# The fourth edge pass of a graph network: the root of the layer norm moved from GpSimd, tile by tile, to VectorE and ScalarE, four tiles at once

## The chip, the cores and the metric
One core of a Trainium2 chip runs the whole program. The metric is the device time of one execution in microseconds (us), the median of several runs; the profile is taken of one further execution.

## The reference, cut to what matters
Four graph layers are applied to `x` (50000 nodes, 128 channels) with 25000 edges `src -> dst`, sorted by `dst`. Each takes `h = relu(layernorm(x))` and adds the layer's output to `x`. The third layer (`L2` in the names) is the one at hand:

```python
h = silu(concat(x[row], x[col]) @ wm1 + bm1)
messages = h @ wm2 + bm2
aggr = segment_sum(messages, row)
u = silu(concat(x, aggr) @ wu1 + bu1)
y = x + (u @ wu2 + bu2)
yn = (y - mean(y)) * rsqrt(var(y) + EPS)
out = yn * gamma + beta
```

Rows without an edge are finished by a pass over all nodes. Rows that have edges are computed again by a pass over edges, the fourth of five, and written over the node pass's result.

## The kernel before, in words
The program is a chain of stages, each with its own buffers and closed by a barrier. The fourth edge pass (`edges_fourth`) takes the edges in 196 tiles of 128. Each engine runs its own list of steps, `step(i)`; within step i it does, for different tiles, the work of several lags: `s.at(lag, i, b0)` is tile t = i - lag, in ring slot b of 8. The order of the blocks inside a step is written out by hand and is the order of the engine's queue. Engines wait on counting semaphores: `w.done(e, name, n)` until step `name` of tile n is done, `w.freed(e, name, n)` until that of n - 8 is done, so that the slot can be used again (`back` gives another distance); `w.landed` and `w.drained` wait for transfers in and out.

What the lags do before the change:

- Lag 0, GpSimd (POOL): two indirect gathers of 128 rows of 1 KB, `XS` (the row's node) and `XD` (the neighbour), both through L1082.
- Lag 2: TensorE spreads the keys into `krow` (L1099) and transposes both halves of the tile into `hT` (L2154), once the gathers have landed; ScalarE copies it to `HT` (L2106); VectorE builds the masks `same` and `carry` (L1106, L1107).
- Lag 3: `m` on TensorE (L2145, L2146), a Sigmoid `SM` on ScalarE (L2101), `MT` on VectorE (L2077).
- Lag 4: `q` and `QQ`. Lag 5: the sums by segment, `tot`, and ScalarE's copy `totsb` (L1122).
- Lag 6: `u` (L2130, L2131), a Sigmoid `SU` on ScalarE (L2092), `UT` on VectorE (L2066).
- Lag 7: `y` (L2120 to L2123: the bias row, `UT` by `wu2`, `HT` by the identity, which adds x). VectorE: `XB` = x + beta (L2058), mean and variance of `y` (L768, L778). POOL: variance + EPS (L787), then its power of -1/2 (L790), for one tile, a column of 128 numbers.
- Lag 8: VectorE: `YG` = (y - mean) * gamma (L2049) and `XB` += `YG` * root (L2053), at the head of its step; POOL scatters `XB` to the output (L1093), at the head of its own.

So POOL's queue in a step is: scatter, addition of EPS, power, gather `XS`, gather `XD`. VectorE's is: the two instructions of lag 8, then lags 7, 6, 4, 3, 2. ScalarE's: lags 6, 5, 3, 2. TensorE's: lags 7, 6, 5, 4, 3, 2. `w_out` and `rows_out` are weights that an earlier stage (`row_tables`) builds for the node pass: `wu2`, the identity and the bias, each multiplied by a centring matrix (identity minus 1/128), so that a product with them has the mean of each row taken off.

Of the kernel before, what the change touches and what calls it, by code (L numbers as in the profile page):

```python
# [13 lines left out]
P = 128  # L14
F32 = mybir.dt.float32
BF16 = mybir.dt.bfloat16
I32 = mybir.dt.int32
ALU = mybir.AluOpType
ACT = mybir.ActivationFunctionType
AX = mybir.AxisListType  # L20

C = 128
# [3 lines left out]
EPS = 1e-5  # L26
# [1966 lines left out]
def edges_fourth(nc, k):  # L1993
# [3 lines left out]
    with Phase(nc) as ctx:  # L1997
        L = LONG
        sb = lambda name, shape, count=L: [ctx.enter_context(nc.sbuf_tensor(f"e4_{name}{b}", shape, F32))
                                           for b in range(count)]  # L2000
        p = EdgePass(nc, ctx, "e4", k, 1, "hT ht m sm mt q qq u su ut y" + PowerNorm.steps("b") + "xb yg x3", "",
                     "s_in d_in x_out", L)
        w = p.w
        lnB = PowerNorm(nc, ctx, "e4", k, w, 1, p.turn, "x3", "b")
        XS, XD = sb("XS", [P, 2 * C]), sb("XD", [P, 2 * C])
        HT = sb("HT", [C, 2, P])
        SM, MT, QQ, SU, UT = (sb(n, [P, C]) for n in ("SM", "MT", "QQ", "SU", "UT"))
# [11 lines left out]
        @block.gpsimd  # L2019
        def _(pool):  # L2020
            def step(i, b0):
                if at := s.at(8, i, b0):
                    t, b, n = at
                    w.done(pool, "x3", n)
                    p.scatter(pool, k.out, XB[b][:, :], t, b, "x_out")
                if at := s.at(7, i, b0):
                    t, b, n = at
                    lnB.power(pool, b, n)
                if at := s.at(0, i, b0):
                    t, b, n = at  # L2030
                    w.freed(pool, "xb", n)
                    p.gather(pool, XS[b][:, :], k.XH, 0, t, b, "s_in")
                    w.freed(pool, "hT", n)
                    p.gather(pool, XD[b][:, :], k.XH, 1, t, b, "d_in")

            s.each(pool, step, 8)
            w.drain(pool, "x_out", T)

        @block.vector
        def _(dve):  # L2040
            p.start(dve)

            def step(i, b0):
                if at := s.at(8, i, b0):
                    t, b, n = at

                    w.done(dve, "b_rs", n)
                    w.freed(dve, "x3", n)
                    dve.scalar_tensor_tensor(YG[b][:, :], y[b % 2][:, 0:C], lnB.mv[b][:, 0, 0:1], k.spread[:, 2, :],  # L2049
                                             ALU.subtract, ALU.mult).then_inc(w["yg"], 1)  # L2050
                    w.done(dve, "yg", n)
                    w.done(dve, "xb", n)
                    dve.scalar_tensor_tensor(XB[b][:, :], YG[b][:, :], lnB.rs[b][:, 0:1], XB[b][:, :],  # L2053
                                             ALU.mult, ALU.add).then_inc(w["x3"], 1)
                if at := s.at(7, i, b0):
                    t, b, n = at
                    w.drained(dve, "x_out", b, n)
                    dve.tensor_tensor(XB[b][:, :], XS[b][:, 0:C], k.spread[:, 3, :], ALU.add).then_inc(w["xb"], 1)  # L2058
                    w.done(dve, "y", n)
                    lnB.stats(dve, y[b % 2][:, 0:C].rearrange("p (a c) -> p a c", a=1), b, n)  # L2060
                    lnB.mean(dve, b, n)
                if at := s.at(6, i, b0):
                    t, b, n = at
                    w.done(dve, "su", n)
                    w.freed(dve, "y", n)
                    dve.scalar_tensor_tensor(UT[b][:, :], u[:, 0:P], k.bu1_col[:, :], SU[b][:, :], ALU.add, ALU.mult)\  # L2066
                        .then_inc(w["ut"], 1)
                if at := s.at(4, i, b0):
                    t, b, n = at
                    w.done(dve, "q", n)  # L2070
                    w.freed(dve, "tot", n)
                    dve.tensor_tensor(QQ[b][:, :], q[:, 0:C], k.cb[:, :], ALU.add).then_inc(w["qq"], 1)
                if at := s.at(3, i, b0):
                    t, b, n = at
                    w.done(dve, "sm", n)
                    w.freed(dve, "q", n)
                    dve.scalar_tensor_tensor(MT[b][:, :], m[:, 0:P], k.bm1_col[:, :], SM[b][:, :], ALU.add, ALU.mult)\  # L2077
                        .then_inc(w["mt"], 1)
                if at := s.at(2, i, b0):
                    t, b, n = at  # L2080
                    p.masks(dve, [krow, krow], t, b, n)

            s.each(dve, step, 8)

        @block.scalar
        def _(act):
            def step(i, b0):
                if at := s.at(6, i, b0):
                    t, b, n = at
                    w.done(act, "u", n)  # L2090
                    w.freed(act, "ut", n)
                    act.activation(SU[b][:, :], u[:, 0:P], ACT.Sigmoid, bias=k.bu1_col[:, :]).then_inc(w["su"], 1)  # L2092
                if at := s.at(5, i, b0):
                    t, b, n = at
                    w.freed(act, "u", n)
                    p.keep_sums(act, [tot, tot], b, n)
                if at := s.at(3, i, b0):
                    t, b, n = at
                    w.done(act, "m", n)
                    w.freed(act, "mt", n)  # L2100
                    act.activation(SM[b][:, :], m[:, 0:P], ACT.Sigmoid, bias=k.bm1_col[:, :]).then_inc(w["sm"], 1)  # L2101
                if at := s.at(2, i, b0):
                    t, b, n = at
                    w.done(act, "hT", n)
                    w.freed(act, "y", n)
                    act.copy(HT[b][:, :, :].rearrange("c s p -> c (s p)"), hT[:, 0:2 * P]).then_inc(w["ht"], 1)  # L2106

            s.each(act, step, 6)

        @block.tensor  # L2110
        def _(pe):
            pe.wait_ge(p.zeroed, 1)

            def step(i, b0):
                if at := s.at(7, i, b0):
                    t, b, n = at
                    w.done(pe, "ut", n)
                    w.freed(pe, "x3", n, 2)

                    pe.matmul(y[b % 2][:, 0:C], k.ones3[:, :], k.rows3[:, 6, :], start=True, stop=False,  # L2120
                              skip_group_check=True)
                    pe.matmul(y[b % 2][:, 0:C], UT[b][:, :], k.wu2[:, :], start=False, stop=True, skip_group_check=True)
                    pe.matmul(y[b % 2][:, 0:C], HT[b][:, 0, :], k.ident[:, :], start=False, stop=True,  # L2123
                              skip_group_check=True).then_inc(w["y"], 1)
                if at := s.at(6, i, b0):
                    t, b, n = at
                    w.done(pe, "totsb", n)
                    w.freed(pe, "ut", n, 1)

                    pe.matmul(u[:, 0:P], k.wu1a[:, :], HT[b][:, 0, :], start=True, stop=False)  # L2130
                    pe.matmul(u[:, 0:P], p.totsb[b][:, :], k.ident[:, :], start=False, stop=True).then_inc(w["u"], 1)  # L2131
                if at := s.at(5, i, b0):
                    t, b, n = at
                    w.done(pe, "qq", n)
                    p.sums(pe, [tot, tot], [QQ[b][:, :]], b, n)
                if at := s.at(4, i, b0):
                    t, b, n = at
                    w.done(pe, "mt", n)
                    w.freed(pe, "qq", n, 1)
                    pe.matmul(q[:, 0:C], MT[b][:, :], k.wc[:, :], start=True, stop=True).then_inc(w["q"], 1)  # L2140
                if at := s.at(3, i, b0):
                    t, b, n = at
                    w.done(pe, "ht", n)
                    w.freed(pe, "mt", n, 1)
                    pe.matmul(m[:, 0:P], k.wm1a[:, :], HT[b][:, 0, :], start=True, stop=False)  # L2145
                    pe.matmul(m[:, 0:P], k.wm1b[:, :], HT[b][:, 1, :], start=False, stop=True).then_inc(w["m"], 1)  # L2146
                if at := s.at(2, i, b0):
                    t, b, n = at
                    p.spread_keys(pe, [krow, krow], t, b, n, 1)
                    w.landed(pe, "s_in", b, n)  # L2150
                    w.landed(pe, "d_in", b, n)
                    w.freed(pe, "ht", n, 1)
                    for half, rows in enumerate((XS[b], XD[b])):
                        last = pe.transpose(hT[:, half * P:(half + 1) * P], rows[:, C:2 * C], k.ident[:, :])  # L2154
                    last.then_inc(w["hT"], 1)

            s.each(pe, step, 7)


# [254 lines left out]
```

## Time and profile before

| | |
|---|---|
| median of 3 runs | 6086.34 us (6085.5 to 6087.3) |
| the profiled execution | 6087.41 us, of it the span from first to last instruction 6085.6 us |
| mean granted TensorE clock | 0.807 |
| busy over the span | PE 74%, DVE 70%, POOL 66%, ACT 41% |

PE is TensorE's matmul, PEld its weight load, DVE VectorE, ACT ScalarE, POOL GpSimd. The fourth edge pass lies between about 4338 and 5293 us. Shares over the whole span mix stages with different limits, so the rows below are of this pass unless they say otherwise. The granted clock is a share of TensorE's full 2.4 GHz; in a row of a stretch it is a mean.

### The profile page before, as it was taken

To read this page: it belongs to the slowest core of one execution; us is meant where nothing else is said; L and a number is where in the kernel's file an instruction comes from. 1 tells how busy PE (TensorE), PEld (TensorE's weight loads), DVE (VectorE), ACT (ScalarE), POOL (GpSimd) and SP (SyncE) were. 2 spreads that over 40 slices of the span, in tenths; PEclk is the share of its full clock that TensorE was granted. 3 is DMA by queue.
4 is the path that set the end of the run, shared out by engine and by line. 5 is a ranking of instruction groups with operands and counts; after the bars stand their busy time and mean duration, and the time that the engine had idled before them with its cause. 6 is when DMAs were issued, how large, how long until landed. Compare 5 with 4: busy or idle time off the path is not lost. (4 is left out here: it accounts for less than half of the span.)

```text
span 6085.6 us, 105588 instructions
## 1 busy us (share of the span) xinstructions
PE 4481.8 (74%) x22422; PEld 3198.6 (53%) x22422; DVE 4250.0 (70%) x18480; ACT 2478.5 (41%) x6573; POOL 4002.6 (66%) x4813
## 2 busy tenths in 40 slices
PE   7776665499989998998999957777777777666610
PEld 2232222377766666665666645555566666555510
DVE  8877776666655554778999967777555555599920
ACT  0122221377754443333444458888322222244410
POOL 0577777566665554555666637676788888777767
PEclk9999998699975555999999978888888888755555
DMA  0000000366642222663333335555222222122222
GB/s 7 2 1 1 1 1 7 103 220 217 221 129 80 81 80 80 193 193 99 93 94 94 94 113 173 173 173 173 89 67 66 67 66 66 54 77 77 77 80 81
DMA packets 727032, 572.40 MB, mean 94 GB/s; under 512 B 99616, under 2 KB 630804, under 8 KB 726501
## 3 DMA queue, kind: packets, MB, share of 16 engines
q1 hardware_dynamic: 626148, 387.56, 21.0%
q0 software_dynamic: 100352, 179.07, 10.7%
q8 instruction: 173, 2.83, 0.2%
q14 instruction: 359, 2.93, 0.2%
HBM read 284.76 MB, written 295.91 MB: 95 GB/s over the span
## 5 line engine op out<-in xcount | busy, mean ns | idle before, releaser
L1122 ACT COPY e_totsb<-e_tot 128x128 f32<-128x128 f32 x980 | 255.9, 261 | 645.0 <-PE e_tot L1116 630.5
L364 ACT COPY so_base<-so_run 128x392 f32<-128x392 f32 x392 | 190.2, 485 | 803.8 <-PE so_run L322 634.4
L1099 PE MATMUL e_krow<-ident,key 128*128 128x128 f32 x1960 | 493.1, 344 | 28.7 <-DVE e_totsb L1078 28.7
L1116 PE MATMUL e_tot<-e_totsb,e_carry 128*128 128x128 f32 x1960 | 497.8, 347 | 0.0
L318 PE MATMUL so_pick<-so_base,so_lo_t 128*128 128x392 f32 x784 | 381.2, 571 | 133.2 <-DVE so_got L265 129.1
L1082 POOL DMA_INDIRECT e_XX<-out,index x392 | 385.0, 982 | 129.4 <-issue 78.5
L392 POOL DMA_INDIRECT pairs_dram<-so_numbers,so_place x392 | 385.9, 984 | 109.1 <-POOL so_place L388 109.1
L1582 PE MATMUL e_rel<-w_rel,e_HT 128*128 128x512 f32 x784 | 385.1, 614 | 65.0 <-DVE e_PM L1508 65.0
L1099 PEld LDWEIGHTS e_krow<-ident,key 128*128 128x128 f32 x1960 | 410.0, 259 | 29.6 <-DVE e_totsb L1078 29.6
L1116 PEld LDWEIGHTS e_tot<-e_totsb,e_carry 128*128 128x128 f32 x1960 | 412.9, 261 | 0.0
L1107 DVE TENSOR_SCALAR e_carry<-e_krow,key,last 128x128 f32<-128x128 f32 x980 | 394.9, 403 | 0.0
L1115 PE MATMUL e_tot<-e_MSG,e_same 128*128 128x128 f32 x784 | 247.5, 409 | 197.3 <-DVE e_MSG L2252 149.9
L1106 DVE TENSOR_SCALAR e_same<-e_krow,key 128x128 f32<-128x128 f32 x980 | 336.5, 343 | 71.1 <-PE e_krow L1099 70.3
L265 DVE CUSTOM_DVE_ANT_0 so_picked<-so_pick,so_one_hi 128x392 f32<-128x392 f32 x392 | 222.1, 567 | 205.6 <-POOL so_place L388 192.0
L1093 POOL DMA_INDIRECT ox_dram<-e_OX,index x196 | 198.2, 1011 | 228.7 <-DVE e_OX L1498 215.5
L374 POOL DMA_INDIRECT so_numbers<-linked_dram,so_place_i x196 | 193.7, 988 | 235.3 <-DMA linked_dram<-so_linked 172.1
L2049 DVE SCALAR_TENSOR_TENSOR e_YG<-e_y,e_b_mv,spread 128x128 f32<-128x128 f32 x196 | 68.7, 351 | 386.4 <-POOL e_b_rs L790 386.4
L1088 POOL DMA_INDIRECT e_XS<-ox_dram,linked_i x196 | 281.2, 1435 | 78.8 <-issue 59.1
L1082 POOL DMA_INDIRECT e_XD<-in_x,index x196 | 184.7, 942 | 200.3 <-ACT e_HD L1303 185.5
L1088 POOL DMA_INDIRECT e_GS<-g_dram,linked_i x196 | 184.8, 943 | 176.1 <-PE e_tot L1116 142.2
L1115 PE MATMUL e_tot<-e_GS,e_same 128*128 128x128 f32 x784 | 241.8, 401 | 77.6 <-issue 47.6
L1115 PEld LDWEIGHTS e_tot<-e_MSG,e_same 128*128 128x128 f32 x784 | 157.8, 252 | 255.2 <-DVE e_MSG L2252 193.2
(421 smaller groups left out, 15030.6 us busy)
## 6 DMA issues: line engine op xcount, KB each, us to landing
ox_dram<-e_XO SPq DMA_DIRECT2D x196, 128.0 KB
n_X<-in_x SPq DMA_DIRECT2D x97, 256.0 KB
h_dram<-n_H SPq DMA_DIRECT2D x97, 256.0 KB
ox_dram<-n_X SPq DMA_DIRECT2D x97, 256.0 KB, 2.6
g_dram<-n_G SPq DMA_DIRECT2D x97, 256.0 KB, 2.7
ox_dram<-n_O SPq DMA_DIRECT2D x97, 256.0 KB, 3.1
n_O<-ox_dram SPq DMA_DIRECT2D x97, 256.0 KB
n_X<-ox_dram SPq DMA_DIRECT2D x97, 256.0 KB
```

Of the source, the lines that this page charges most:

```text
L265: dve.tensor_tensor_reduce(picked[:, o, :], pick_ps[o][:, 0:HI], one_hi[:, c, o, :], 1.0, 0.0, ALU.mult, ALU.add, got[:, o, :]).then_inc(p ...
L318: pe.matmul(pick_ps[o][:, 0:HI], lo_t[:, c, o, :], base[:, o, :], start=True, stop=False, skip_group_check=True)
L392: pool.indirect_dma_start(k.pairs[o], bass.IndirectOffsetOnAxis(ap=place[q][:, 0:1], axis=0), numbers[o][:, t, :], None).then_inc(put_out[ ...
L1082: pool.indirect_dma_start(tile, None, table, bass.IndirectOffsetOnAxis(ap=self.k.index[:, self.o, t, which:which + 1], axis=0))\
L1088: pool.indirect_dma_start(tile, None, table, bass.IndirectOffsetOnAxis(ap=self.k.linked_i[:, t:t + 1], axis=0))\
L1099: pe.matmul(banks[b % 2][:, 0:P], self.k.key[:, self.o, t + 1:t + 2].to_broadcast([P, P]), self.k.ident[:, :], start=True, stop=True).then ...
L1106: dve.tensor_scalar(self.same[b][:, :], banks[b % 2][:, 0:P], self.k.key[:, self.o, t + 1:t + 2], None, ALU.is_equal)
L1107: dve.tensor_scalar(self.carry[b][:, :], banks[b % 2][:, 0:P], self.k.key[:, self.o, t:t + 1], self.k.last[:, :], ALU.is_equal, ALU.mult). ...
L1115: pe.matmul(banks[b % 2][:, 0:C], self.same[b][:, :], rows, start=i == 0, stop=False)
L1116: pe.matmul(banks[b % 2][:, 0:C], self.carry[b][:, :], self.totsb[(b - 1) % self.L][:, :], start=False, stop=True).then_inc(self.w["tot"], 1)
L1122: act.copy(self.totsb[b][:, :], banks[b % 2][:, 0:C]).then_inc(self.w["totsb"], 1)
L1582: last = pe.matmul(rel[h][:, :], HT[b][:, 0, :], k.w_rel[:, h * 4:h * 4 + 4, :].rearrange("c r d -> c (r d)"), start=True, stop=True)
```

## The change
The inverse deviation is computed for a group of four tiles. Statistics of a tile go into a column of a shared tile `mv` of four; when the fourth is there, VectorE adds EPS to the four variances and takes the reciprocal, at two places of its step, and ScalarE takes the square root (`Sqrt`) at the end of its own. POOL keeps only gathers and scatters. As `y` now comes out of TensorE with its mean taken off (`w_out`, `rows_out`), `YG` is a plain product with gamma and moves to lag 7; it is computed before the root is known and frees `y`'s bank. The last addition (`XB` += `YG` * root) moves from the head of VectorE's step, lag 8, to lag 12, behind `MT`, and the scatter with it to lag 12.

```diff
-        lnB = PowerNorm(nc, ctx, "e4", k, w, 1, p.turn, "x3", "b")
+        quad = lambda name, width: [ctx.enter_context(nc.sbuf_tensor(f"e4_{name}{b}", [P, 4, width], F32)) for b in range(4)]
+        mv, ve, iv, rs = quad("mv", 2), quad("ve", 1), quad("iv", 1), quad("rs", 1)
...
         def _(pool):
             def step(i, b0):
-                if at := s.at(8, i, b0):
+                if at := s.at(12, i, b0):
                     t, b, n = at
                     w.done(pool, "x3", n)
                     p.scatter(pool, k.out, XB[b][:, :], t, b, "x_out")
-                if at := s.at(7, i, b0):
-                    t, b, n = at
-                    lnB.power(pool, b, n)
...
         def _(dve):
-                if at := s.at(8, i, b0):
-                    w.done(dve, "b_rs", n)
-                    w.freed(dve, "x3", n)
-                    dve.scalar_tensor_tensor(YG[b][:, :], y[b % 2][:, 0:C], lnB.mv[b][:, 0, 0:1], k.spread[:, 2, :],
-                                             ALU.subtract, ALU.mult).then_inc(w["yg"], 1)
-                    w.done(dve, "yg", n)
-                    w.done(dve, "xb", n)
-                    dve.scalar_tensor_tensor(XB[b][:, :], YG[b][:, :], lnB.rs[b][:, 0:1], XB[b][:, :],
-                                             ALU.mult, ALU.add).then_inc(w["x3"], 1)
                 if at := s.at(7, i, b0):
...
-                    lnB.stats(dve, y[b % 2][:, 0:C].rearrange("p (a c) -> p a c", a=1), b, n)
-                    lnB.mean(dve, b, n)
+                    dve.bn_stats(six[b][:, :], y[b % 2][:, 0:C]).then_inc(w["six"], 1)
+                    w.freed(dve, "x3", n)
+                    dve.tensor_tensor(YG[b][:, :], y[b % 2][:, 0:C], k.spread[:, 2, :], ALU.mult).then_inc(w["yg"], 1)
+                    w.done(dve, "six", n)
+                    if t >= 16:
+                        dve.wait_ge(quad_ve, t // 4 - 3)
+                    dve.bn_aggr(mv[t // 4 % 4][:, t % 4, :], six[b][:, :]).then_inc(w["mv"], 1)
...
+                if (at := s.at(7, i, b0)) and at[0] % 4 == 3:
+                    dve.tensor_scalar(ve[Q % 4][:, :, 0], mv[Q % 4][:, :, 1], EPS, None, ALU.add).then_inc(quad_ve, 1)
                 if at := s.at(3, i, b0):
...
+                if (at := s.at(7, i, b0)) and at[0] % 4 == 3:
+                    dve.reciprocal(iv[Q % 4][:, :, 0], ve[Q % 4][:, :, 0]).then_inc(quad_iv, 1)
+                if at := s.at(12, i, b0):
+                    t, b, n = at
+                    dve.wait_ge(quad_rs, t // 4 + 1)
+                    w.done(dve, "yg", n)
+                    w.done(dve, "xb", n)
+                    dve.scalar_tensor_tensor(XB[b][:, :], YG[b][:, :], rs[t // 4 % 4][:, t % 4, :], XB[b][:, :],
+                                             ALU.mult, ALU.add).then_inc(w["x3"], 1)
                 if at := s.at(2, i, b0):
...
         def _(act):
+                if (at := s.at(7, i, b0)) and at[0] % 4 == 3:
+                    Q = at[0] // 4
+                    act.wait_ge(quad_iv, Q + 1)
+                    if Q >= 4:
+                        w.done(act, "x3", 4 * (Q - 3))
+                    act.activation(rs[Q % 4][:, :, 0], iv[Q % 4][:, :, 0], ACT.Sqrt).then_inc(quad_rs, 1)
...
         def _(pe):
-                    w.freed(pe, "x3", n, 2)
-                    pe.matmul(y[b % 2][:, 0:C], k.ones3[:, :], k.rows3[:, 6, :], start=True, stop=False,
+                    w.freed(pe, "yg", n, 2)
+                    pe.matmul(y[b % 2][:, 0:C], k.ones3[:, :], k.rows_out[:, 0, :], start=True, stop=False,
                               skip_group_check=True)
-                    pe.matmul(y[b % 2][:, 0:C], UT[b][:, :], k.wu2[:, :], start=False, stop=True, skip_group_check=True)
-                    pe.matmul(y[b % 2][:, 0:C], HT[b][:, 0, :], k.ident[:, :], start=False, stop=True,
+                    pe.matmul(y[b % 2][:, 0:C], UT[b][:, :], k.w_out[:, 0, :], start=False, stop=True, skip_group_check=True)
+                    pe.matmul(y[b % 2][:, 0:C], HT[b][:, 0, :], k.w_out[:, 1, :], start=False, stop=True,
                               skip_group_check=True).then_inc(w["y"], 1)
```

## Rows read from the trace of the kernel before

**Rows 1.** Stretches: us, busy PE, PEld, DVE, ACT, POOL, granted clock, DMA share, GB/s.

```profile
4360.00:5260.00 900.00, 680.76 (x4307) 606.29 (x4305) 486.69 (x1870) 257.25 (x750) 726.67 (x935) 0.84 0.22 66
...
4807.20:4809.60 2.40, 2.40 (x13) 2.40 (x13) 0.77 (x3) 0.37 (x1) 1.81 (x2) 0.53 0.34 101
...
5320.00:5500.00 180.00, 113.83 (x415) 93.49 (x415) 176.62 (x1037) 78.26 (x276) 137.04 (x141) 0.50 0.29 77
```

**Rows 2.** Timeline of POOL over one step: start us, duration us, instruction, idle before.

```profile
4715.64 0.95 POOL L1082 DMA_INDIRECT e_XD<-xh_dram,index  x1 [0.30 <-PE e_hT L2154]
4716.89 1.02 POOL L1093 DMA_INDIRECT out<-e_XB,index  x1 [0.30 <-issue]
4717.93 0.26 POOL L787 TENSOR_SCALAR e_b_ve<-e_b_mv 128x1 f32<-128x1 f32 x1
4718.27 0.57 POOL L790 TENSOR_TENSOR e_b_rs<-e_b_ve,minus_half 128x1 f32<-128x1 f32 x1
4719.04 1.09 POOL L1082 DMA_INDIRECT e_XS<-xh_dram,index  x1 [0.20 <-issue]
```

**Rows 3.** Timeline: POOL's first scatter, and that of step 195, the last with gathers.

```profile
4360.69 1.02 POOL L1093 DMA_INDIRECT out<-e_XB,index  x1 [0.31 <-issue]
...
5261.57 1.02 POOL L1093 DMA_INDIRECT out<-e_XB,index  x1 [0.30 <-issue]
```

**Rows 4.** Waits from 4400 to 5250 us: total, times, longest.

```profile
DVE e_YG L2049 <- POOL e_b_rs L790: 354.0, 177, 2.8
```

**Rows 5.** Timeline of POOL near the pass's start: a gather behind a gather.

```profile
4348.65 0.95 POOL L1082 DMA_INDIRECT e_XS<-xh_dram,index  x1 [0.30 <-issue]
```

**Rows 6.** Timeline of step 7, near the pass's start: TensorE, ScalarE and VectorE.

```profile
4354.91 0.23 PE L2120 MATMUL e_y<-rows,ones 3*128 3x128 bf16 x1
...
4356.26 0.37 ACT L2092 ACTIVATE e_SU<-e_u,bu_col 128x128 f32<-128x128 f32 x1 [0.87 <-PE e_u L2131]
...
4357.38 0.37 ACT L2101 ACTIVATE e_SM<-e_m,bm_col 128x128 f32<-128x128 f32 x1 [0.35 <-PE e_m L2146]
4357.40 0.27 PE L2154 MATMUL e_hT<-ident,e_XS 128*128 128x128 f32 x1
...
4357.72 0.23 PE L2120 MATMUL e_y<-rows,ones 3*128 3x128 bf16 x1
4357.78 0.35 DVE L2077 SCALAR_TENSOR_TENSOR e_MT<-e_m,bm_col,e_SM 128x128 f32<-128x128 f32 x1 [0.55 <-ACT e_SM L2101]
4357.82 0.37 ACT L2106 COPY e_HT<-e_hT 128x256 f32<-128x256 f32 x1
...
4358.05 0.34 DVE L1106 TENSOR_SCALAR e_same<-e_krow,key 128x128 f32<-128x128 f32 x1
```

**Rows 7.** Timeline in the pass's tail: a last addition, and the scatter that waits for it.

```profile
5279.57 0.35 DVE L2053 SCALAR_TENSOR_TENSOR e_XB<-e_YG,e_b_rs,e_XB 128x128 f32<-128x128 f32 x1
5280.73 1.09 POOL L1093 DMA_INDIRECT out<-e_XB,index  x1 [1.58 <-DVE e_b_mv L778]
```

**Rows 8.** Timeline: a gather's issue, and transposes that waited for a gather to land.

```profile
4412.15 0.95 POOL L1082 DMA_INDIRECT e_XD<-xh_dram,index  x1 [0.30 <-DVE e_b_mv L778]
...
4415.23 0.30 PE L2154 MATMUL e_hT<-ident,e_XS 128*128 128x128 f32 x1 [0.16 <-issue]
...
4719.97 0.30 PE L2154 MATMUL e_hT<-ident,e_XS 128*128 128x128 f32 x1 [1.39 <-issue]
```

**Rows 9.** Timeline of ScalarE in the node stage, where two functions alternate.

```profile
4012.63 1.28 ACT L1906 ACT_TABLE_LOAD   x1
4013.93 1.33 ACT L1906 ACTIVATE n_G<-n_G,half_pi 128x512 f32<-128x512 f32 x2
```

**Rows 10.** Instructions by line, whole span: busy us, mean ns, idle before.

```profile
L1167 ACT ACTIVATE e_ln_rs<-e_ln_iv 128x2 f32<-128x2 f32 (+1 forms) x588 | 114.9, 195 | 15.9 <-DVE e_ln_iv L1162 15.8
```

**Rows 11.** Timeline of a step at the lower clock: its first matmul and its Sigmoid.

```profile
4806.99 0.22 PE L2120 MATMUL e_y<-rows,ones 3*128 3x128 bf16 x1 [1.83 <-DVE e_UT L2066]
...
4811.09 0.37 ACT L2101 ACTIVATE e_SM<-e_m,bm_col 128x128 f32<-128x128 f32 x1 [0.79 <-PE e_m L2146]
```

More of the change, by code:

```diff
@@ L2000, in edges_fourth @@
                                            for b in range(count)]
-        p = EdgePass(nc, ctx, "e4", k, 1, "hT ht m sm mt q qq u su ut y" + PowerNorm.steps("b") + "xb yg x3", "",
+        p = EdgePass(nc, ctx, "e4", k, 1, "hT ht m sm mt q qq u su ut y six mv xb yg x3", "",
                      "s_in d_in x_out", L)
         w = p.w
-        lnB = PowerNorm(nc, ctx, "e4", k, w, 1, p.turn, "x3", "b")
+        quad = lambda name, width: [ctx.enter_context(nc.sbuf_tensor(f"e4_{name}{b}", [P, 4, width], F32)) for b in range(4)]
+        mv, ve, iv, rs = quad("mv", 2), quad("ve", 1), quad("iv", 1), quad("rs", 1)
+        quad_ve, quad_iv, quad_rs = (ctx.semaphore("e4_" + n) for n in ("quad_ve", "quad_iv", "quad_rs"))
+        six = sb("six", [P, 6])
         XS, XD = sb("XS", [P, 2 * C]), sb("XD", [P, 2 * C])
@@ L2034, in step @@
                     p.gather(pool, XD[b][:, :], k.XH, 1, t, b, "d_in")
-            s.each(pool, step, 8)
+            s.each(pool, step, 12)
             w.drain(pool, "x_out", T)
@@ L2043, in step @@
             def step(i, b0):
-                if at := s.at(8, i, b0):
-                    t, b, n = at
-                    w.done(dve, "b_rs", n)
-                    w.freed(dve, "x3", n)
-                    dve.scalar_tensor_tensor(YG[b][:, :], y[b % 2][:, 0:C], lnB.mv[b][:, 0, 0:1], k.spread[:, 2, :],
-                                             ALU.subtract, ALU.mult).then_inc(w["yg"], 1)
-                    w.done(dve, "yg", n)
-                    w.done(dve, "xb", n)
-                    dve.scalar_tensor_tensor(XB[b][:, :], YG[b][:, :], lnB.rs[b][:, 0:1], XB[b][:, :],
-                                             ALU.mult, ALU.add).then_inc(w["x3"], 1)
                 if at := s.at(7, i, b0):
@@ L2059, in step @@
                     w.done(dve, "y", n)
-                    lnB.stats(dve, y[b % 2][:, 0:C].rearrange("p (a c) -> p a c", a=1), b, n)
-                    lnB.mean(dve, b, n)
+                    w.freed(dve, "mv", n)
+                    dve.bn_stats(six[b][:, :], y[b % 2][:, 0:C]).then_inc(w["six"], 1)
[5 more added lines that the diff above has]
+                    dve.bn_aggr(mv[t // 4 % 4][:, t % 4, :], six[b][:, :]).then_inc(w["mv"], 1)
                 if at := s.at(6, i, b0):
@@ L2072, in step @@
                     dve.tensor_tensor(QQ[b][:, :], q[:, 0:C], k.cb[:, :], ALU.add).then_inc(w["qq"], 1)
+                if (at := s.at(7, i, b0)) and at[0] % 4 == 3:
+                    t, b, n = at
+                    Q = t // 4
+                    w.done(dve, "mv", n)
+                    if Q >= 4:
+                        dve.wait_ge(quad_iv, Q - 3)
+                    dve.tensor_scalar(ve[Q % 4][:, :, 0], mv[Q % 4][:, :, 1], EPS, None, ALU.add).then_inc(quad_ve, 1)
                 if at := s.at(3, i, b0):
@@ L2078, in step @@
                         .then_inc(w["mt"], 1)
+                if (at := s.at(7, i, b0)) and at[0] % 4 == 3:
+                    t, b, n = at
+                    Q = t // 4
+                    dve.wait_ge(quad_ve, Q + 1)
+                    if Q >= 4:
+                        dve.wait_ge(quad_rs, Q - 3)
+                    dve.reciprocal(iv[Q % 4][:, :, 0], ve[Q % 4][:, :, 0]).then_inc(quad_iv, 1)
+                if at := s.at(12, i, b0):
+                    t, b, n = at
+                    dve.wait_ge(quad_rs, t // 4 + 1)
[3 more added lines that the diff above has]
+                                             ALU.mult, ALU.add).then_inc(w["x3"], 1)
                 if at := s.at(2, i, b0):
@@ L2081, in step @@
                     p.masks(dve, [krow, krow], t, b, n)
-            s.each(dve, step, 8)
+            s.each(dve, step, 12)
         @block.scalar
@@ L2106, in step @@
                     act.copy(HT[b][:, :, :].rearrange("c s p -> c (s p)"), hT[:, 0:2 * P]).then_inc(w["ht"], 1)
-            s.each(act, step, 6)
+                if (at := s.at(7, i, b0)) and at[0] % 4 == 3:
+                    Q = at[0] // 4
+                    act.wait_ge(quad_iv, Q + 1)
+                    if Q >= 4:
+                        w.done(act, "x3", 4 * (Q - 3))
+                    act.activation(rs[Q % 4][:, :, 0], iv[Q % 4][:, :, 0], ACT.Sqrt).then_inc(quad_rs, 1)
+            s.each(act, step, 7)
         @block.tensor
```

## The prediction
> **What bounds the kernel now.** I read the windows view first, because the change touches only the fourth edge pass: it runs there from about 4338 to 5293 us, one tile a step. In its steady stretch GpSimd (POOL) is busy for 726.67 of 900 us, TensorE for 681, VectorE for 487 and ScalarE for 257 [rows 1]. Busy time alone doesn't name the bound, so next comes POOL's timeline: gather XD, scatter, the addition of EPS, the power, gather XS, with 0.30 us or less between any two of them and nothing waited for [rows 2]. POOL is full. Its first and its last steady scatter are 4360.69 and 5261.57, 187 steps apart [rows 3]: 900.88 / 187 = 4.817 us a step. The waits then show the other engines standing behind it: VectorE waits 354.0 us, 177 times, for the root that POOL computes [rows 4]. So what POOL sheds is gained, until another loop is as long.
>
> **What POOL sheds.** Scatter start to next XS start is 4719.04 - 4716.89 = 2.15 us [rows 2]; with the addition (0.26) and power (0.57) gone it is the scatter and one gap, 1.02 + 0.30 = 1.32. XS took 1.09 right behind the power [rows 2], but 0.95 behind another gather, with a gap of 0.30 [rows 5]; XD keeps 0.95 + 0.30. A step of POOL: 1.32 + 1.25 + 1.25 = 3.82 us, 1.00 under today's.
>
> **The new loop.** Before, the scatter's tile was finished at the head of VectorE's step. Now its last addition comes behind `MT`, late in the step, so POOL's scatter and the two gathers queued behind it hang on TensorE's progress in the same step. Let P be the start of a step on TensorE (the `y` matmul). A step at full clock: P = 4354.91, next P 4357.72, so 2.81 long; `SU` starts at P + 1.35, `SM` at P + 2.47, `MT` at P + 2.87, VectorE's next instruction at P + 3.14 [rows 6]. The last addition has the shape it had, 0.35 [rows 7], so it ends at P + 3.49 (in one step of four the reciprocal, over four columns, stands ahead of it: between nothing and the 0.27 from `MT` to its neighbour; left out). Where POOL really has to wait for that addition, the scatter starts 0.81 late: 5280.73 - (5279.57 + 0.35) [rows 7]. From its start to the end of XD are 1.32 + 1.25 + 0.95 = 3.52. Then the gather must land: `hT` had waited for it when it started 4415.23 - 4413.10 = 2.13 after XD's end, and elsewhere 4719.97 - 4716.59 = 3.38 [rows 2, 8]; I take the middle, 2.75. From `hT` to the next P are 0.32 [rows 6]. As tile i is gathered in step i and transposed in step i + 2, all this spans three steps: 3.49 + 0.81 + 3.52 + 2.75 + 0.32 = 10.89 against 3 x 3.82 = 11.46. POOL stays the bound, with a slack of 0.57 us (1.19 to -0.06 over the two landings).
>
> **The Sqrt on ScalarE.** Sigmoid and Sqrt alternate now, and in the node stage a change of function costs a table load of 1.28 us, with the next activation 0.02 behind it [rows 9]; that a plain copy needs none of its own is an assumption (with a load for each, ScalarE's queue alone would grow by another 1.3 us a time, as in the third rival). The Sqrt itself is 0.195 [rows 10]. In one step of four, ScalarE's queue is: copy `HT`, load, Sqrt, load, then `SU` of the next step. With POOL the bound, TensorE waits for the landing, so `HT` starts at the next step's P + 0.10 and ends at P + 0.47 [rows 6]. Then 1.30 + 0.20 + 1.30 brings `SU` to P + 3.27 instead of 1.35, 1.9 late; its 0.37, and `totsb` behind it, bring `SM` to about P + 3.9 instead of 2.47, 1.4 late, and with it `MT` and the last addition. Less the slack: 1.4 - 0.57 = 0.83 in four steps, 0.21 a step (0.05 at the early landing, 0.35 where there is no slack). `UT`, 1.9 late, is due only in the next step. The result of the Sqrt is first used a whole step later, so its own delay costs nothing; with that cover gone it would be the same 1.4.
>
> The load's row is the price I use. The Trainium skill ("ScalarE: Activation LUTs", section "What ACT_TABLE_LOAD costs") adds to each switch a drain of about 1380 ns, 2.66 us in all; this trace shows no such stretch behind the load. By that page `SU` would come another 2.8 us later in each fourth step, and the time would be that of the third rival; by the row it is the sum below.
>
> **TensorE's clock.** The granted clock is 0.84 here [rows 1]; of the levels 2.4 and 1.2 GHz, that is 2 x 0.16 = 0.32 of the time at the lower. There a step's `SM` starts at 4811.09 - 4806.99 = 4.10 instead of 2.47 [rows 11], with 0.53 granted in the stretch [rows 1]: 1.63 late. Before, this fell into TensorE's idle time; now it delays POOL by 1.63 - 0.57 = 1.06. If the share stays 0.32, that is 0.34 a step; if a fuller TensorE keeps the higher level, 0. Nothing here says which, and I take the middle, 0.17. With no slack at all it would be 0.32 x 1.63 = 0.52.
>
> **What costs nothing.** `YG` loses an operand, and two tiny instructions for four tiles are added on VectorE, which is busy 487 of 900 us. The output matmuls keep count and shape (`w_out`, `rows_out` were built already for the node stage). The scatter of a tile is issued in step t + 12, and its `XB` is written again in step t + 15: more than two steps for it to land. The tail behind the last gather has twelve scatters instead of eight. Today each of the eight stands in a chain of two VectorE instructions (0.35 each), the late start (0.81), the scatter (1.02), the addition (0.26) and the power (0.57) [rows 2, 7]: 8 x 3.36 = 27 us. After, seven steps of TensorE at 2.81 and five scatters of 1.32 make 26: taken as nothing.
>
> **The sum.** Steps 8 to 11 now run at TensorE's pace: the scatter of step 12 comes at 4357.72 + 4 x 2.81 + 3.49 + 0.81 = 4373.3, before 4360.69 + 4 x 4.817 = 4380.0 (P of step 8 is 4357.72): 6.7 gained. Then 183 steps to the last gather, each 4.817 before and 3.82 + 0.21 + 0.17 = 4.20 after: 183 x 0.617 = 112.9. Together 119.6. The profiled execution took 6087.41 us, 1.07 over the median of the runs; 6087.4 - 119.6 = 5967.8 there, **5967 us** as a median. 0.2% of it, about 12 us, is what a measurement of this kernel can tell from no change.
>
> **Rivals.**
> 1. *POOL alone sets the pace*: clock whole, stalls inside a larger slack (landings near 2.1). 3.82 to 4.0 a step, 6.7 + 183 x 0.997 = 189 gained at the best: 5897 to 5930. For it: VectorE's and ScalarE's busy time is far from full. Against: slack is shorter than both stalls. Chance 0.23.
> 2. *The new loop is the bound*: late landings, no slack, clock as before. 3.82 + 0.35 + 0.52 = 4.69, 30 gained: 6056; from 4.4 a step on (6003) I count it here. For it: the 3.38 landing and the 0.84 clock. Against: TensorE has less idle time than before. Chance 0.14.
> 3. *A change of table holds ScalarE twice as long as the load*: another 2 x 1.28 late, so (1.4 + 2.56 - 0.57) / 4 = 0.85 a step, 3.82 + 0.85 + 0.17 = 4.84; gain 6.7 - 4.2 = 2.5, 6084: no change, and the edit wouldn't pay. For it: nothing in the rows; against it: the activation that starts 0.02 behind the load [rows 9]. The Trainium skill's drain, in the section named above, would do this. Chance 0.03.
> 4. *TensorE at the lower level throughout*, the one that ends slower. In passes one and five the clock is 0.50 (the fifth: [rows 1]). A step of 2.81 stretched by 4.10 / 2.47 is 4.66 at least, and doubled 5.62; at the middle, 5.14, the time is 183 x 0.32 - 6.7 = 52 more: 6139. It decides once the mean step is above 4.85. Against it: the pass before gives 0.84 with more idle time on TensorE than it will have. Chance 0.05.
>
> **How the numbers follow.** My forecast, 4.0 to 4.4 a step (5930 to 6003), has 0.55; the rivals 0.45. The range takes in rivals 1 and 2: 5895 to 6052, leaving some 0.1 out. Faster by over 0.2%: 0.55 + 0.23 + 0.14 = 0.92. Within: rival 3, 0.03. Slower: 0.05.
>
> **What would show it.** POOL's rows: scatter, XS, XD alone, with gaps of 0.30 in most steps and a longer one ahead of the scatter about once in four. ScalarE: 49 Sqrt and close to 98 loads of 1.28. `SU` late by 1.9 once in four steps. The granted clock at or above 0.84. I am wrong if gaps ahead of the scatter stand in every step (then the loop is the bound), if loads come more than twice in four tiles, or if the clock falls.

## The result, and the profile after

| | before | after |
|---|---|---|
| median of four runs, us | 6086.59 | 5919.63 (5910.4 to 5923.16) |
| the profiled execution, us | 6087.41 | 5910.40 |
| mean granted clock of the span | 0.807 | 0.827 |

The ratio is 0.9724 (95% interval 0.9707 to 0.974): 167 us less. The prediction was 5967 in 5895 to 6052; the time lies in the range, but in the corner of rival 1, not of the forecast. Two later repeats of the changed kernel gave 5918 and 5914. The profiled execution is the fastest of the four, 9 us under their median.

POOL first, over one step (start, duration, instruction, idle before), against [rows 2]:

```profile
4742.95 1.01 POOL L1093 DMA_INDIRECT out<-e_XB,index  x1 [0.30 <-issue]
4744.27 0.97 POOL L1082 DMA_INDIRECT e_XS<-xh_dram,index  x1 [0.30 <-issue]
4745.55 0.95 POOL L1082 DMA_INDIRECT e_XD<-xh_dram,index  x1 [0.30 <-issue]
4746.81 1.01 POOL L1093 DMA_INDIRECT out<-e_XB,index  x1 [0.30 <-issue]
```

Scatter, two gathers, gaps of 0.30, and 4746.81 - 4742.95 = 3.86 us from scatter to scatter: POOL is still full, with three instructions instead of five. Its first scatter and that of step 195, against [rows 3]:

```profile
4373.36 1.03 POOL L1093 DMA_INDIRECT out<-e_XB,index  x1 [4.53 <-DVE e_XB L2094]
...
5085.41 1.01 POOL L1093 DMA_INDIRECT out<-e_XB,index  x1 [0.30 <-issue]
```

That is 712.05 / 183 = 3.891 us a step, where it was 4.817. The sum of the profiled executions closes: 183 x (4.817 - 3.891) = 169.5, and 4380.0 - 4373.4 = 6.6 in the first steps (the prediction had 4373.3 for that scatter), together 176.1 of 177.0.

The stretches of the pass, against [rows 1] (us, busy PE, PEld, DVE, ACT, POOL, granted clock):

```profile
4345.00:5090.00 745.00, 581.09 (x4440) 503.48 (x4438) 476.72 (x2011) 382.32 (x915) 564.96 (x572) 1.00 0.28 82
```

The granted clock is 1.00, that is 2.4 GHz, all through, where it was 0.84 on average. Third, one step of four on ScalarE, with its TensorE step, last addition and scatter:

```profile
4752.62 0.23 PE L2143 MATMUL e_y<-rows_out,ones 3*128 3x128 bf16 x1
...
4752.73 0.37 ACT L2123 COPY e_HT<-e_hT 128x256 f32<-128x256 f32 x1 [1.20 <-PE e_hT L2177]
4753.12 1.28 ACT L2129 ACT_TABLE_LOAD   x1
4754.41 0.20 ACT L2129 ACTIVATE e_rs<-e_iv 128x4 f32<-128x4 f32 x1
4754.63 1.28 ACT L2109 ACT_TABLE_LOAD   x1
4755.93 0.37 ACT L2109 ACTIVATE e_SU<-e_u,bu_col 128x128 f32<-128x128 f32 x1
...
4756.34 0.38 ACT L2118 ACTIVATE e_SM<-e_m,bm_col 128x128 f32<-128x128 f32 x1
...
4757.05 0.34 DVE L2094 SCALAR_TENSOR_TENSOR e_XB<-e_YG,e_rs,e_XB 128x128 f32<-128x128 f32 x1
...
4758.52 1.01 POOL L1093 DMA_INDIRECT out<-e_XB,index  x1 [0.30 <-issue]
```

The stall is there as it was worked out: `SU` starts at P + 3.31 (P = 4752.62; forecast 3.27, undisturbed 1.35), `SM` at P + 3.72 (3.9), the addition ends at P + 4.77 (4.89). But the scatter comes 1.13 us after that end. It needs 0.81 [rows 7] (0.83 in the runs below where it waits), so in this group nothing is lost and 0.3 us are left. Of the 43 scatters behind such a stall, from tile 8 to tile 179, four came late, by 0.6 us together. The groups of ScalarE's loads in the pass (busy us, mean ns):

```profile
L2129 ACT ACT_TABLE_LOAD x49 | 62.9, 1283 | 0.9
L2109 ACT ACT_TABLE_LOAD x48 | 61.6, 1283 | 0.8
```

97 loads, two in each group of four: 124.5 us of ScalarE, nearly all hidden. And the landing of a gather, against [rows 8] (a gather's issue, the transposes that waited for it):

```profile
4753.39 0.95 POOL L1082 DMA_INDIRECT e_XD<-xh_dram,index  x1 [0.30 <-issue]
...
4756.27 0.30 PE L2177 MATMUL e_hT<-ident,e_XS 128*128 128x128 f32 x1 [0.99 <-issue]
```

4756.27 - 4754.34 = 1.93 us. TensorE now waits for a landing in nearly every step, so nearly every landing can be read: over 174 such waits from 4380 to 5070 us the median is 1.90, nine in ten are under 2.21, the longest is 2.78. In the kernel before, the same reading finds 18, with a median of 2.79. Did the landing itself get shorter? The traces tell without any wait, by the last of the 16 semaphore updates of each gather, counted from the end of XD: before, from 4380 to 5250 us, the median is 1.82 us over 180 gathers, and 2.81 over the 21 that TensorE waited for; after, it is 1.81. The usual landing is the same in both kernels; what differs is which of them a wait shows.

### The profile page after: what moved, and what is told of

It is laid out like the page before. It is cut to its first block and busy times, and to the rows that moved or that the text cites. A ratio compares the mean times of both kernels' runs of the same rounds, so it can differ in the third digit from the quotient of the medians.

```text
span 5908.6 us, 104968 instructions
## 1 busy us (share of the span) xinstructions
PE 4354.0 (74%) x22422; PEld 3071.4 (52%) x22422; DVE 4225.5 (72%) x18578; ACT 2598.7 (44%) x6718; POOL 3824.3 (65%) x4421
## 5 line engine op out<-in xcount | busy, mean ns | idle before, releaser
L1099 PE MATMUL e_krow<-ident,key 128*128 128x128 f32 x1960 | 479.2, 335 | 31.7 <-SPq L693 16.9
L1116 PE MATMUL e_tot<-e_totsb,e_carry 128*128 128x128 f32 x1960 | 477.7, 334 | 0.0
L1099 PEld LDWEIGHTS e_krow<-ident,key 128*128 128x128 f32 x1960 | 395.2, 250 | 32.5 <-DVE e_totsb L1078 32.5
L1116 PEld LDWEIGHTS e_tot<-e_totsb,e_carry 128*128 128x128 f32 x1960 | 394.3, 249 | 0.0
L1232 DVE TENSOR_SCALAR e_rs<-e_ln_rs,dinv 128x1 f32<-128x1 f32 x196 | 53.5, 273 | 312.0 <-ACT e_ln_rs L1167 312.0
```

The lines of the kernel that those rows point to most:

```text
L1099: pe.matmul(banks[b % 2][:, 0:P], self.k.key[:, self.o, t + 1:t + 2].to_broadcast([P, P]), self.k.ident[:, :], start=True, stop=True).then ...
L1116: pe.matmul(banks[b % 2][:, 0:C], self.carry[b][:, :], self.totsb[(b - 1) % self.L][:, :], start=False, stop=True).then_inc(self.w["tot"], 1)
```

## The experiments

Times are medians of four to ten runs. The kernel before was run beside each group of experiments (medians from 6086.7 to 6090.6), and ratios are to that.

**e0: the changed kernel again.** No edit.

> The changed kernel itself, once more, beside the experiments. Every theory expects 5910 to 5923 us and, in the fourth edge pass, a scatter every 3.85 to 3.89 us with gaps of 0.30 on GpSimd.

5918.09 us, ratio 0.9718 (0.9702 to 0.9734). Its profile has the first scatter at 4376.71 and a mean step of 3.90: some of the spread between executions of this kernel lies there.

**e1: without the table loads.**

```diff
-                    act.activation(rs[Q % 4][:, :, 0], iv[Q % 4][:, :, 0], ACT.Sqrt).then_inc(quad_rs, 1)
+                    act.copy(rs[Q % 4][:, :, 0], iv[Q % 4][:, :, 0]).then_inc(quad_rs, 1)
```

> ScalarE copies the inverse variance instead of taking its root (the root is left out), so the 97 table loads of the fourth pass go. Theory A (GpSimd's three transfers alone set the pace, the loads lie inside the slack ahead of the scatter): no change, 5910 to 5925 us. Theory B (as predicted: each group of four loses 0.8 us to the loads): 0.21 us a step less, 183 x 0.21 = 38 us less than the changed kernel, about 5880 us.

5911.82 us, ratio 0.9708 (0.9692 to 0.9725): 6 us under e0, and not 38. The changed kernel's own medians lie between 5914 and 5920, so the 6 are not to be told from nothing. The loads cost the pass a few us if anything; theory B, my own sum, falls.

**e2: twice as many loads.**

```diff
                     act.activation(rs[Q % 4][:, :, 0], iv[Q % 4][:, :, 0], ACT.Sqrt).then_inc(quad_rs, 1)
+                    act.activation(extra_a[Q % 4][:, :, 0], iv[Q % 4][:, :, 0], ACT.Sigmoid)
+                    act.activation(extra_b[Q % 4][:, :, 0], iv[Q % 4][:, :, 0], ACT.Sqrt)
```

> Behind each Sqrt a Sigmoid and another Sqrt of four columns into a scratch tile: four table loads a group instead of two, some 3.0 us more of ScalarE in one step of four. Theory A with the slack that the trace of the changed kernel shows: in the step behind a Sqrt the scatter starts 1.13 us after the last addition and needs 0.81, so 0.3 us are left; each group then loses 3.0 - 0.3 = 2.7 us, 46 groups: 124 us more, about 6045 us. Theory C (GpSimd runs far enough ahead that ScalarE doesn't matter at all): no change.

6083.68 us, ratio 0.999 (0.998 to 0.9999): 166 us over e0, nearly the whole gain gone. Theory C falls. One group in the timeline (POOL's scatters, and the first matmul and the Sigmoid of TensorE's step after the stall):

```profile
4757.02 1.01 POOL L1093 DMA_INDIRECT out<-e_XB,index  x1 [3.11 <-DVE e_XB L2095]
...
4761.83 1.01 POOL L1093 DMA_INDIRECT out<-e_XB,index  x1 [1.27 <-DVE e_XB L2095]
...
4755.54 0.28 PE L2146 MATMUL e_y<-rows_out,ones 3*128 3x128 bf16 x1 [3.10 <-DVE e_UT L2063]
...
4759.99 0.37 ACT L2119 ACTIVATE e_SM<-e_m,bm_col 128x128 f32<-128x128 f32 x1 [0.96 <-PE e_m L2172]
```

The first scatter waits 3.11 - 0.30 = 2.81 us too long, where 2.7 was expected. The second waits 0.97 more, which was not: TensorE had stood for 3.1 us, and in the step that follows, `SM` comes at P + 4.45 instead of 2.47. That step, and the whole stretch (us, busy PE, PEld, DVE, ACT, POOL, granted clock):

```profile
4755.54:4760.74 5.20, 5.20 (x23) 4.75 (x24) 3.00 (x13) 1.24 (x4) 2.93 (x3) 0.50 0.12 37
...
4400.00:5060.00 660.00, 478.22 (x3188) 426.44 (x3187) 342.31 (x1452) 379.93 (x798) 409.36 (x417) 0.86 0.23 67
```

The step runs at 0.50, the lower level. At the higher one the addition would have ended at P + 3.49 = 4759.03, and 0.83 later, at 4759.86, the scatter could have started, a microsecond before POOL came to it at 4760.86: the second wait is the clock's. Over 43 groups the two waits are 2.85 and 0.74 on average; all that POOL's gaps ahead of the scatter exceed 0.30 in the pass is 164 us, against 166 measured. So the spare time is small, and a stall that goes 2.8 us beyond it was paid for twice.

**e3: the power back on POOL, for nobody.**

```diff
...
+                if at := s.at(7, i, b0):
+                    t, b, n = at
+                    pool.tensor_scalar(pv[b][:, :], k.ones[:, 0:1], EPS, None, ALU.add).then_inc(w["pv"], 1)
+                    w.done(pool, "pv", n)
+                    pool.tensor_tensor(pr[b][:, :], pv[b][:, :], k.minus_half[:, 0:1], ALU.pow)
```

> The addition and the power are put back on GpSimd, once per tile as before, but on constants into a scratch tile, and nobody uses or awaits them. Theory A (GpSimd's queue is the bound): 0.97 us a step more, 183 x 0.97 = 178 us, about 6095 us, a step of 4.8 us again; and with TensorE idle for longer in each step the granted clock of the pass falls from 1.00 towards the 0.84 of before. Theory D (the gain came from the wait for the root, taken out of VectorE's queue): well under 6000 us.

6086.86 us, ratio 0.9994 (0.9985 to 1.0004), 8 us under theory A's forecast. POOL over a step, and the stretch:

```profile
4741.93 1.03 POOL L1093 DMA_INDIRECT out<-e_XB,index  x1 [0.30 <-issue]
4742.97 0.27 POOL L2033 TENSOR_SCALAR e_pv<-ones 128x1 f32<-128x1 f32 x1
4743.32 0.57 POOL L2035 TENSOR_TENSOR e_pr<-e_pv,minus_half 128x1 f32<-128x1 f32 x1
4744.08 1.09 POOL L1082 DMA_INDIRECT e_XS<-xh_dram,index  x1 [0.20 <-issue]
```

```profile
4400.00:5060.00 660.00, 505.74 (x3143) 446.33 (x3144) 351.52 (x1431) 276.64 (x648) 537.48 (x683) 0.83 0.22 66
```

A root that nobody waits for takes the whole gain back, 169 us: it was POOL's queue, not VectorE's wait [rows 4]; theory D falls. And the granted clock is 0.83 again, with all the rest of the change in place: the higher clock came with POOL's shorter queue. What the changed kernel would take at 0.84 no run shows.

**e4: four at once, but still on POOL.**

```diff
+                if (at := s.at(8, i, b0)) and at[0] % 4 == 3:
+                    t, b, n = at
+                    Q = t // 4
+                    w.done(pool, "mv", n)
+                    pool.tensor_scalar(ve[Q % 4][:, :, 0], mv[Q % 4][:, :, 1], EPS, None, ALU.add).then_inc(quad_ve, 1)
+                    pool.wait_ge(quad_ve, Q + 1)
...
+                    pool.tensor_tensor(rs[Q % 4][:, :, 0], ve[Q % 4][:, :, 0], k.minus_half[:, 0:4], ALU.pow).then_inc(quad_rs, 1)
...
-                    dve.tensor_scalar(ve[Q % 4][:, :, 0], mv[Q % 4][:, :, 1], EPS, None, ALU.add).then_inc(quad_ve, 1)
...
-                    dve.reciprocal(iv[Q % 4][:, :, 0], ve[Q % 4][:, :, 0]).then_inc(quad_iv, 1)
...
-                    act.activation(rs[Q % 4][:, :, 0], iv[Q % 4][:, :, 0], ACT.Sqrt).then_inc(quad_rs, 1)
```

> Grouping without moving: the addition and the power stay on GpSimd, but for four tiles at once (128x4); VectorE's reciprocal and ScalarE's Sqrt, and with them the table loads, are taken out. All else as in the changed kernel. Theory A (GpSimd's queue is the bound): one pair in four steps, 0.26 + 1.03 us (the power of 128x4 in the node stage) + 0.14 for the slower gather behind it, 0.36 a step, 183 x 0.36 = 65 us over the changed kernel, about 5985 us. If only leaving GpSimd altogether helps, near 6087 us; if grouping is all of it, near 5920.

5983.78 us, ratio 0.9829 (0.9813 to 0.9846), 1 us from the forecast by theory A. The groups on POOL (busy us, mean ns, idle before):

```profile
L2038 POOL TENSOR_TENSOR e_rs<-e_ve,minus_half 128x4 f32<-128x4 f32 x49 | 51.1, 1042 | 4.1
L2034 POOL TENSOR_SCALAR e_ve<-e_mv 128x4 f32<-128x4 f32 x49 | 13.2, 269 | 0.7
```

A power of four columns costs 1.04 us, one of one column 0.57. Grouping alone is worth 1.71% or about 103 us; leaving POOL adds the other 66. The granted clock from 4400 to 5060 us is 0.98 here, with a step of 4.26.

**e5: the centred weights alone**, in the kernel before.

```diff
-                    dve.scalar_tensor_tensor(YG[b][:, :], y[b % 2][:, 0:C], lnB.mv[b][:, 0, 0:1], k.spread[:, 2, :],
-                                             ALU.subtract, ALU.mult).then_inc(w["yg"], 1)
+                    dve.tensor_tensor(YG[b][:, :], y[b % 2][:, 0:C], k.spread[:, 2, :], ALU.mult).then_inc(w["yg"], 1)
...
-                    pe.matmul(y[b % 2][:, 0:C], k.ones3[:, :], k.rows3[:, 6, :], start=True, stop=False,
+                    pe.matmul(y[b % 2][:, 0:C], k.ones3[:, :], k.rows_out[:, 0, :], start=True, stop=False,
...
-                    pe.matmul(y[b % 2][:, 0:C], UT[b][:, :], k.wu2[:, :], start=False, stop=True, skip_group_check=True)
-                    pe.matmul(y[b % 2][:, 0:C], HT[b][:, 0, :], k.ident[:, :], start=False, stop=True,
+                    pe.matmul(y[b % 2][:, 0:C], UT[b][:, :], k.w_out[:, 0, :], start=False, stop=True, skip_group_check=True)
+                    pe.matmul(y[b % 2][:, 0:C], HT[b][:, 0, :], k.w_out[:, 1, :], start=False, stop=True,
```

> The kernel before with the centred output weights alone: YG is a plain product, at its old place; power and lags as before. Theory A: GpSimd's queue is untouched, so no change: 6083 to 6090 us. If the shorter YG counted, 0.07 us a step, 13 us less.

6086.25 us, ratio 0.9999 (0.9989 to 1.0009): nothing. The weights bring no time of their own; with them `YG` needs no mean and can be computed ahead of the statistics.

**e7: a Sqrt in every step.**

```diff
+                elif at := s.at(7, i, b0):
+                    t, b, n = at
+                    act.activation(extra[b][:, :], k.ones[:, 0:4], ACT.Sqrt)
```

> The changed kernel with a Sqrt of four columns in every step instead of one in four (the others on constants into a scratch tile), so two table loads a step. Theory A with the slack of the trace: every last addition comes 1.2 us later, but the loop over three steps stays under GpSimd's 11.55 us; what decides is ScalarE's own queue (3.9 us a step when nothing is waited for) and UT, which it makes late for the next step: 3.95 to 4.15 us a step, 10 to 50 us over the changed kernel, 5930 to 5970 us. Theory B (1.4 us late less a slack of 0.57, lost in each step): 0.8 a step, 6070 us.

5929.17 us, ratio 0.9739 (0.9723 to 0.9755): 11 us over e0, 1 us below theory A's range; theory B falls by far. TensorE waits now for `UT`, for 64.9 us in all:

```profile
PE e_y L2147 <- DVE e_UT L2063: 64.9, 135, 1.2
```

One stall of this length fits into every step but for these 11 us; twice the length in one step of four doesn't (e2).

**e8: a stall longer by 0.7 us.**

```diff
+                    for j in range(6):
+                        act.activation(extra[Q % 4][:, :, j], iv[Q % 4][:, :, 0], ACT.Sqrt)
```

> Behind each Sqrt six more Sqrt of four columns into scratch columns, without further table loads: by 0.1 to 0.2 us each, 0.6 to 1.2 us more of ScalarE in one step of four. Theory A (in the step behind a Sqrt the scatter has 0.3 us to spare, by the median of 44 groups in the trace of the changed kernel): a group loses 0.3 to 0.9 us, 46 groups: 14 to 41 us, 5932 to 5960 us. If the spare time were the 1.5 us of the other steps: no change, 5918 us.

5940.01 us, ratio 0.9756 (0.974 to 0.9773): 22 us over e0. The six take 0.67 us, and the scatter behind them is late:

```profile
4755.41 0.67 ACT L2132 ACTIVATE e_extra<-e_iv 128x4 f32<-128x4 f32 x6
...
4759.67 1.01 POOL L1093 DMA_INDIRECT out<-e_XB,index  x1 [0.71 <-issue]
```

0.71 - 0.30 = 0.41 a group (0.43 on average over 43 groups), 0.67 less 0.41 is 0.26 of spare time, and 46 x 0.41 = 19 of the 22 us. This is the spare time measured by itself. In 14 of the 43 groups the next scatter waits too, and the granted clock of the step behind the stall is 0.82 on average: the second price of e2, in part.

**e9: two pairs of loads, the addition at the head of VectorE's step.** e2's two lines on ScalarE, and the addition and the scatter at lag 13:

```diff
...
+                if at := s.at(13, i, b0):
...
+                    dve.scalar_tensor_tensor(XB[b][:, :], YG[b][:, :], rs[t // 4 % 4][:, t % 4, :], XB[b][:, :],
+                                             ALU.mult, ALU.add).then_inc(w["x3"], 1)
                 if at := s.at(7, i, b0):
...
-                if at := s.at(12, i, b0):
...
-                    dve.scalar_tensor_tensor(XB[b][:, :], YG[b][:, :], rs[t // 4 % 4][:, t % 4, :], XB[b][:, :],
-                                             ALU.mult, ALU.add).then_inc(w["x3"], 1)
```

> Four table loads a group, as in the run with two pairs, but the last addition stands at the head of VectorE's step, one lag later (13), where it hangs on nothing of the same step. Theory A (ScalarE's stall reaches GpSimd by way of the last addition behind MT alone): in the stalled step the addition ends some 8.75 us after the start of TensorE's step, the scatter of the next step is due at 9.75 and needs 0.81: hidden by 0.2 us; 5920 to 5960 us, as TensorE still stands 3 us in one step of four and may fall to the lower clock. Rival (ScalarE's and TensorE's lost time is itself the price): about 6080 us, as with two pairs.

5992.31 us, ratio 0.9845 (0.9829 to 0.9861): 91 us of e2's 166 are back, 74 stay; neither forecast. Two scatters in a group of four still wait:

```profile
4753.53 1.02 POOL L1093 DMA_INDIRECT out<-e_XB,index  x1 [1.46 <-DVE e_XB L2051]
...
4757.88 1.02 POOL L1093 DMA_INDIRECT out<-e_XB,index  x1 [0.81 <-DVE e_XB L2051]
```

1.16 + 0.51 = 1.67 over their gaps, times 46 is 77. So the place behind `MT` carries a little over half of the stall to POOL. For the rest I take it that VectorE's whole step, held up by `UT`, is late; how it divides between VectorE's order and the clock (0.90 granted from 4400 to 5060 us) was not taken apart.

**e10, e11, e12: the addition at the head, alone.** e10 and e12 are e9 without the extra table loads; e11 is the changed kernel with no edit.

> The changed kernel with the last addition at the head of VectorE's step at lag 13, nothing else. Theory A: GpSimd's queue is the bound and the order of VectorE's step is not: no change but for one more step in the tail, 5915 to 5925 us, with the scatter's time to spare some 3 us longer in every step.

> The changed kernel once more, for a comparison of one part in a thousand with the next one on the same chip: 5915 to 5921 us.

> The changed kernel with the last addition at the head of VectorE's step (lag 13), once more. If the 9 us by which it was shorter are its own: 5904 to 5912 us, its median below every run of the changed kernel. If they lay in how the clock starts in the pass's first steps: within 4 us of the changed kernel.

e10: 5908.55 us, ratio 0.9704 (0.9687 to 0.972). Side by side, five runs each: changed kernel 5913.86 (5911.36 to 5916.0), head 5903.43 (5902.07 to 5906.02). I had expected no change in e10; 10 us less are repeated, and this version beats both kernels. POOL's groups in the pass say where, first of e11 (changed kernel), then of e12 (head):

```profile
L1093 POOL DMA_INDIRECT out<-e_XB,index x196 | 198.6, 1013 | 80.5 <-issue 57.3 <-DVE e_XB L2094 22.5 <-DMA out<-e_XB,index 0.6
L1082 POOL DMA_INDIRECT e_XS<-xh_dram,index x196 | 194.3, 992 | 64.1 <-issue 57.3 <-SPq L60 4.7 <-DVE e_XB L2094 2.1
```

```profile
L1093 POOL DMA_INDIRECT out<-e_XB,index x196 | 200.4, 1022 | 72.1 <-issue 53.8 <-DVE e_XB L2050 17.6 <-DMA out<-e_XB,index 0.6
L1082 POOL DMA_INDIRECT e_XS<-xh_dram,index x195 | 190.0, 974 | 59.4 <-issue 57.6 <-DVE e_XB L2055 1.2 <-DVE e_XB L2050 0.6
```

POOL idles 8.4 us less ahead of the scatters, and `XS` takes 18 ns less each, 3.5 us in all; the scatters take 1.8 us more. Of the 8.4, 4.8 lie in the steady steps: 12 scatters come late there in e11, none in e12. The stalls, then, were not wholly hidden in the changed kernel: some groups had no spare time left. Another 2.2 lie ahead of the pass's first scatter, the rest in the tail. Why `XS` is shorter stays open.

## Why the prediction was right, and where it was wrong

The direction and the bound were right. The time lies in the range because the range took in rival 1; the forecast itself, 4.0 to 4.4 us a step, did not come true.

- *POOL's queue is the bound, and what it sheds is gained.* Right: e3 gives it all back with a root that nobody uses, e4 gives back what four columns on POOL cost, to 1 us.
- *A step of POOL: 3.82.* Measured 3.86 undisturbed and 3.89 on average: `XS` takes 0.99 on average and `XD` 0.96, not 0.95 both, the gaps are a little over 0.30, and a few scatters wait. 0.07 x 183 = 13 us too little. A longer gap ahead of the scatter was expected about once in four steps; it came behind four stalls of 43.
- *The loads on ScalarE.* Their number, length and the lateness of `SU` (1.9) came as predicted. The drain of 1380 ns that the Trainium skill ("ScalarE: Activation LUTs", section "What ACT_TABLE_LOAD costs") counts in is not in this trace either: the Sqrt starts 0.01 us behind its load, `SU` 0.02 behind its own, and each load 0.02 behind the instruction ahead of it. Rival 3 falls with it.
- *The slack of 0.57 us.* This is the step that failed. It took the middle, 2.75, of two landings, 2.13 and 3.38, and both were read where TensorE had been seen to wait. In the kernel before, TensorE was seldom early enough to wait at all; a wait showed mostly where a landing was late (2.81 by the semaphores, against 1.82 for all). The usual time from XD's end to `hT` is 1.90 where TensorE waits. With it the slack would have been 11.46 - (3.49 + 0.81 + 3.52 + 1.90 + 0.32) = 1.42, and a delay of 1.4, which measured 1.28, fits. The charge of 0.21 a step, 38 us, was not there: without the loads e1 is 6 us shorter, and e8 finds 0.26 us still free behind the stall.
- *The clock, 0.17 a step.* Nothing in the rows said which of its ends to take, and the middle was wrong: 1.00 was granted, 31 us. The prediction named the direction (a fuller TensorE) without giving it weight. With the power back in POOL's queue the clock is back at 0.83 (e3).
- The sum: 0.07 - 0.21 - 0.17 = -0.31 a step, 57 us, on 119.6 makes 176.3; the profiled executions differ by 177.0. Rival 1, with a chance of 0.23, is what happened. The head of the pass (4373.3 against 4373.36) was right, but so close only by luck: in repeats the same scatter comes at 4374.34 (e11) and 4376.71 (e0). The tail, taken as nothing, was 1 us.
- *Rival 2's loop* exists: e2 and e8 reach it with 3.0 and 0.7 us more on ScalarE.

## What to carry to other kernels

An engine that is busy without gaps over a stage sets its pace, and instructions taken from its queue are worth their time and gaps, until the next loop; the next loop's slack decides what the new work elsewhere may cost. Waits seen in a trace are a chosen sample: a latency read from an engine that seldom waits is that of the late cases, so take its size from a stage where the engine waits each time. A shorter queue on the bounding engine can bring TensorE's clock back, and a stall longer than the slack can lose it again: the two ends were 1.00 and 0.83 (e3) here, and the middle between them had no row behind it.

## What the runs showed of the hardware that was not expected

- POOL's power costs 0.57 us for 128x1 and 1.04 us for 128x4: four columns cost less than two single ones (e4).
- A gather on POOL takes 1.09 us behind a power (e3) and 0.96 (`XD`) to 0.99 (`XS`) on average behind another transfer (the profile after).
- Beyond the spare time the second price of a stall is the clock: in e2, 0.74 us a group on average (0.97 in the group shown) after TensorE had stood for 3.1 us, with 0.50 granted in the step that follows.
